# Channel-major x and output for a selective scan beside a sign-weight FFN, two states per scan, products added in groups of four states

**Profiler page.** The page is one execution under the profiler, slowest core; times in us unless marked ns, Lnnn a source line. Parts: engine busy times, 40 slices in busy tenths (PEclk is TensorE's granted clock), DMA queues, the critical chain, the costliest instruction groups (busy, mean ns, idle before and its releaser), DMA issues.

```text
span 4322.9 us, 76248 instructions; the slowest of 8 cores (4299.7 to 4322.9 us)
## 1 busy us (share of the span) xinstructions
PE 4002.9 (93%) x20224; PEld 1951.2 (45%) x20224; DVE 3888.9 (90%) x3369; ACT 2615.8 (61%) x4677; POOL 3798.7 (88%) x3054
## 2 busy tenths in 40 slices
PE   3787877699999999999999999999999999999999
PEld 2333433344544454444444445444454445544444
DVE  3898888699999999999989899999999999999997
ACT  4998776666547665466546665476654765445542
POOL 2888787599999998999989999889998999899997
PEclk8999998899999999999999999999999999999999
DMA  6998999977987778877798678887788777876776
GB/s 203 292 281 255 293 303 305 268 180 178 229 226 199 183 181 231 232 184 189 191 243 215 170 190 215 234 197 176 192 232 217 191 182 190 227 202 151 176 181 170
DMA packets 620396, 924.42 MB, mean 214 GB/s; under 512 B 109216, under 2 KB 371648, under 8 KB 615360
## 3 DMA queue, kind: packets, MB, share of 16 engines
q1 hardware_dynamic: 553872, 681.97, 51.1%
q0 software_dynamic: 64512, 234.91, 29.5%
q10 hardware_dynamic: 1584, 2.65, 0.2%
HBM read 566.78 MB, written 117.70 MB: 158 GB/s over the span
## 4 chain that ended last, share of the span: by engine, by line
PE 35%; DVE 20%; issue 16%; DMA 11%; POOL 9%; ACT 5%; SPq 3%; DVEq 1%; ACTq 0%; POOLq 0%
PE ps_f L443 31%; DVE ps_h L679 17%; POOL Bu L785 7%; DMA acc<-w_t 6%; ACT wr L584 2%; PE ps_z L413 2%; DMA ld<-w 1%; DVE w_t L700 1%; DMA wr<-scr_w 1%; SPq L831 1%; POOL acc L808 1%; ACT ps_h L618 1%; PE ps_m L394 1%; DMA scr_w<-wr 1%; POOL acc L800 1%
## 5 line engine op out<-in xcount | busy, mean ns | idle before, releaser
L785 POOL TENSOR_TENSOR Bu<-u,bct 128x512 f32<-128x512 f32 x2048 | 2396.4, 1210 | 233.7 <-DVE ps_h L679 194.0
L679 DVE TENSOR_TENSOR_SCAN ps_h<-ps_h,st,Bu 128x512 f32<-128x512 f32 x1536 | 1904.2, 1277 | 86.2 <-POOL Bu L785 46.3
L443 PE MATMUL ps_f<-hid,wr 128*128 128x512 bf16 x8192 | 1853.8, 384 | 137.4 <-ACT wr L584 106.6
L443 PE MATMUL ps_f<-xn,wr 128*128 128x512 bf16 x8192 | 1849.0, 383 | 115.3 <-ACT wr L584 82.8
L618 ACT ACTIVATE ps_h<-delta,negA 128x512 f32<-128x512 f32 x2048 | 1331.4, 682 | 506.1 <-DVE w_t L700 309.2
L443 PEld LDWEIGHTS ps_f<-hid,wr 128*128 128x128 fp8e4 x8192 | 802.8, 99 | 1093.9 <-issue 206.9
L443 PEld LDWEIGHTS ps_f<-xn,wr 128*128 128x128 fp8e4 x8192 | 792.8, 98 | 1110.5 <-issue 227.1
L700 DVE TENSOR_TENSOR w_t<-ps_h,bct 128x1024 f32<-128x1024 f32 x768 | 940.9, 1225 | 94.4 <-DMA acc<-w_t 14.2
L802 POOL TENSOR_TENSOR acc<-acc,w_t 128x1024 f32<-128x1024 f32 x288 | 677.6, 2353 | 19.8 <-DMA acc<-w_t 14.1
L679 DVE TENSOR_TENSOR_SCAN ps_h<-ps_h,Bu 128x512 f32<-128x512 f32 x512 | 601.7, 1215 | 53.2 <-POOL Bu L785 35.5
L602 ACT COPY st<-ps_h 128x2 f32<-128x2 f32 x768 | 119.0, 155 | 800.9 <-DVE w_t L700 517.9
(11 more groups left out here) (66 smaller groups left out, 1355.0 us busy)
## 6 DMA issues: line engine op xcount, KB each, us to landing
acc<-w_t POOLq DMA_DIRECT2D x448, 512.0 KB, 6.6
wr<-scr_w SPq DMA_DIRECT2D x896, 256.0 KB, 4.1
ld<-w SPq DMA_DIRECT2D x129, 512.0 KB, 9.5
ld<-x SPq DMA_DIRECT2D x98, 512.0 KB, 4.4
hid<-w SPq DMA_DIRECT2D x64, 512.0 KB, 9.2
scr_w<-wr SPq DMA_DIRECT2D x128, 256.0 KB, 10.0
xz<-x SPq DMA_DIRECT2D x128, 256.0 KB, 6.7
scr_z<-xz SPq DMA_DIRECT2D x128, 256.0 KB, 5.7
```

Source lines behind the costliest of these rows:

```text
L443: ins = pe.matmul(ps_f[:, b * 512:(b + 1) * 512], wslot(m)[:, i * 128:(i + 1) * 128], rhs, start=(i == 0 and (j < NJ or q == 0)), stop=(i ...
L679: dve.tensor_tensor_scan(bank, bank, Bu[:, b * TT:(b + 1) * TT], first, ALU.mult, ALU.add).then_inc(s_scan, 1)
L785: pool.tensor_tensor(Bu[:, b * TT:(b + 1) * TT], u_t[:, :], bct[:, n * TT:(n + 1) * TT], ALU.mult).then_inc(s_Bu, 1)
```

**Timings so far.**

- time, runs before: 4317.22 and 4937.01 us (median 4627.12)
- the profiled execution: 4323.99 us
- its span, slowest core: 4322.9 us (cores 4299.7 to 4322.9)
- busy: PE / DVE / POOL / ACT: 4002.9 / 3888.9 / 3798.7 / 2615.8 us
- granted TensorE clock, mean: 0.979 to 0.982
- DMA: 924.42 MB, mean 214 GB/s

**Computes.**

```python
xn = layernorm(x)                                    # x: (16, 2048, 2048) fp32
xz = einsum('btd,rd->btr', xn, W_xproj)              # 128 + 16 + 16 rows
delta_r, B_mat, C_mat = xz[..., :128], xz[..., 128:144], xz[..., 144:]
delta = softplus(einsum('btr,dr->btd', delta_r, W_dt) + b_dt)
A = -exp(A_log)                                      # (2048, 16)
dA = exp(delta[..., None] * A)
Bu = delta[..., None] * B_mat[:, :, None, :] * xn[..., None]
h_t = dA_t * h_{t-1} + Bu_t                          # scan over 2048 tokens, 16 states a channel
y_t = sum(h_t * C_t, axis=-1)                        # over the 16 states
attn = y + xn * D_param
hidden = relu(einsum('bsd,hd->bsh', xn, sign(up_weight)) * up_scale)   # 8192 wide
ffn = einsum('bsh,dh->bsd', hidden, sign(down_weight)) * down_scale * output_scale
return x + attn + ffn
```

**Patch.** x is also given in channel-major order (xt), and the output is written channel-major and transposed on the host, so x and the output meet the scan's results without a transpose: all fp32 transposes, dx and the copy f of the FFN result are gone. DVE joins x * D_param and x in one instruction, and adds the scaled FFN result straight from PSUM in another. POOL adds both halves of the sum to that tile. A scan goes over a pair of states in one instruction of 1024 columns: dA is zero in the first column of each state, and ACT writes the carried state's start value into the first column of Bu. Bu is made for two states by one instruction. The products go into groups of four states; two DMAs add a group of 128x2048 each, and of the last group POOL first adds the two pairs, and a third DMA adds the 128x1024 result. The FFN has three PSUM banks where it had two. In the first token tile, DVE and POOL do the additions without DMA.

```diff
+        def gslot(s, i):
+            return w_t[:, ((3 * s + i) % 2) * 2048:((3 * s + i) % 2 + 1) * 2048]
+
+        def pair_bank(P):
+            return ps_h[:, (P % 2) * 1024:(P % 2 + 1) * 1024]
+
+        def by_state(t):
+            return t.rearrange("p (n t) -> p n t", n=2)
...
+        def group_free(G):
+
+            s, i = divmod(G, 3)
             if s < NDC:
+                return (s_padd, 4 * s + 2 * i + 2) if i < 2 else (s_acc0, 2 * s + 1)
             return s_dadd[i], 16 * (s - NDC + 1)
...
-                s, o = divmod(h - 43, 32)
-                if o == 0 and 0 <= s < STEPS:
-                    if s < NDC:
-                        pe.wait_ge(s_acc0, s + 1)
-                    else:
-                        pe.wait_ge(s_halves, s - NDC + 1)
-                    pe.wait_ge(s_dx, s + 1)
-                    pe.wait_ge(*z_free)
-                    src = [dx[:, :]] + [aslot(s)[:, i * TT:(i + 1) * TT]
-                                        for i in range(4 if s < NDC else 2)]
-                    for i, a in enumerate(src):
-                        for b in range(4):
-                            ins = pe.matmul(ps_z[:, b * 128:(b + 1) * 128],
-                                            a[:, b * 128:(b + 1) * 128], idf[:, :],
-                                            start=(i == 0 and b == 0),
-                                            stop=(i == len(src) - 1),
-                                            is_transpose=True, skip_group_check=True)
-                    ins.then_inc(s_zT, 1)
-                    z_free = (s_zadd, s + 1)
...
+                s, o = divmod(h + 33, 32)
                 if o == 0 and 0 <= s < STEPS:
                     c = s % NDC
                     act.wait_ge(s_dmm, s + 1)
                     if s >= 2:
                         act.wait_ge(s_u, s - 1)
+                        act.wait_ge(s_dA, 3 * PPS * (s - 1))
                     act.activation(dslot(s), ps_m[:, :], AF.Exp,
                                    bias=bdt_sb[:, c:c + 1]).then_inc(s_sp, 1)
                     act.wait_ge(s_sp, s + 1)
                     act.activation(dslot(s), dslot(s), AF.Ln, bias=1.0).then_inc(s_delta, 1)
+                    if s // NDC % SEQ:
+                        act.wait_ge(s_delta, s + 1)
+                        act.activation(dA0[:, (s % 2) * N:(s % 2 + 1) * N],
+                                       negA[:, c * N:(c + 1) * N], AF.Exp,
+                                       scale=dslot(s)[:, 0:1]).then_inc(s_dA0, 1)
...
-                s, o = divmod(h - 13, 32)
-                if o == 0 and 0 <= s < STEPS:
-                    act.wait_ge(s_xc[s % 2], 16 * (s // 2 + 1))
-                    if s:
-                        act.wait_ge(s_zT, s)
-                    act.activation(dx[:, :], xslot(s), AF.Identity,
-                                   scale=dpar_sb[:, s % NDC:s % NDC + 1]).then_inc(s_dx, 1)
-
...
                 P, o = divmod(h + 5, 4)
-                if o == 0 and 0 <= P < NPOS // 2:
-                    s, n = divmod(2 * P, N)
-                    if n == 0:
-                        act.wait_ge(s_delta, s + 1)
+                if o == 0 and 0 <= P < NP + 2:
                     if P >= 2:
                         act.wait_ge(s_w, P - 1)
-                        if carries((P - 2) // 128):
-                            act.wait_ge(s_st, carry_no(2 * (P - 2) + 1))
+                    if P >= 2 and carries((P - 2) // 128):
+                        col = 2 * (P - 2) % (NDC * N)
+                        act.copy(st[:, col:col + 2],
+                                 by_state(pair_bank(P - 2))[:, :, TT - 1]).then_inc(s_st, 1)
+                        act.wait_ge(s_st, carry_no(P - 2))
+                if o == 0 and 0 <= P < NP:
+                    s, j = divmod(P, PPS)
+                    if j == 0:
+                        act.wait_ge(s_delta, s + 1)
                     for e in range(2):
-                        a = (2 * P + e) % LA
-                        col = (s % NDC) * N + n + e
-                        act.activation(ps_h[:, a * 512:(a + 1) * 512], dslot(s), AF.Exp,
+                        col = 2 * P % (NDC * N) + e
+                        act.activation(pair_bank(P)[:, e * TT + 1:(e + 1) * TT],
+                                       dslot(s)[:, 1:TT], AF.Exp,
                                        scale=negA[:, col:col + 1]).then_inc(s_dA, 1)
+                    act.copy(by_state(pair_bank(P))[:, :, 0], cv_sb[:, 3:5]).then_inc(s_dA, 1)
+                    if s // NDC % SEQ:
+                        k, c = divmod(s, NDC)
+                        if j == 0:
+                            act.wait_ge(s_u, s + 1)
+                            act.wait_ge(s_cp, carried_steps(s))
...
+                        for e in range(2):
+                            n = 2 * j + e
+                            o = P % LB * 1024 + e * TT
+                            act.activation(Bu[:, o:o + 1], bct[:, n * TT:n * TT + 1], AF.Identity,
+                                           scale=uslot(s)[:, 0:1],
+                                           bias=dA0[:, (s % 2) * N + n:(s % 2) * N + n + 1]
+                                           ).then_inc(s_put, 1)
...
-                g, o = divmod(h, 2)
-                if o == 0 and 0 <= g < NPOS:
-                    s, n = divmod(g, N)
+                P, o = divmod(h, 4)
+                if o == 0 and 0 <= P < NP:
+                    s, j = divmod(P, PPS)
                     k, c = divmod(s, NDC)
-                    dve.wait_ge(s_dA, g + 1)
-                    dve.wait_ge(s_Bu, g + 1)
-                    first = 0.0
+                    b = P % LB
+                    dve.wait_ge(s_dA, 3 * P + 3)
+                    dve.wait_ge(s_Bu, P + 1)
                     if k % SEQ:
-                        dve.wait_ge(s_st, carry_no(g - 256))
-                        first = st[:, c * N + n:c * N + n + 1]
-                    a, b = g % LA, g % LB
-                    bank = ps_h[:, a * 512:(a + 1) * 512]
-                    dve.tensor_tensor_scan(bank, bank, Bu[:, b * TT:(b + 1) * TT], first,
+                        dve.wait_ge(s_put, N * (carried_steps(s) - 1) + 2 * j + 2)
+                    bank = pair_bank(P)
+                    dve.tensor_tensor_scan(bank, bank, Bu[:, b * 1024:(b + 1) * 1024], 0.0,
                                            ALU.mult, ALU.add).then_inc(s_scan, 1)
...
+                    if j < 2:
+                        to = aslot(s)[:, j * 1024:(j + 1) * 1024]
+                        if j == 0 and s >= 2:
+                            dve.wait_ge(s_y, s - 1)
+                    else:
+                        i = j // 2 - 1
+                        to = gslot(s, i)[:, j % 2 * 1024:(j % 2 + 1) * 1024]
+                        if j % 2 == 0 and 3 * s + i >= 2:
+                            dve.wait_ge(*group_free(3 * s + i - 2))
...
+                    dve.wait_ge(s_scan, P + 1)
+                    dve.tensor_tensor(to, bank, bct[:, (16 + 2 * j) * TT:(18 + 2 * j) * TT],
+                                      ALU.mult).then_inc(s_w, 1)
+
+                s, o = divmod(h - 26, 32)
+                if o == 0 and 0 <= s < STEPS:
+                    c = s % NDC
+                    dve.wait_ge(s_xc[s % 2], 16 * (s // 2 + 1))
+                    dve.wait_ge(s_xt[s % 2], 16 * (s // 2 + 1))
+                    dve.scalar_tensor_tensor(tslot(s), xslot(s), dpar_sb[:, c:c + 1], tslot(s),
+                                             ALU.mult, ALU.add).then_inc(s_t, 1)
+
...
                 for s in o_add_at.get(h, ()):
-                    dve.wait_ge(s_fT, s + 1)
+                    c = s % NDC
+                    m = s // NDC * UPT + NJ + 4 * c + 3
+                    b = turn[m] % NFB
+                    dve.wait_ge(s_mm, m + 1)
                     dve.wait_ge(s_zf[s % 2], 16 * (s // 2 + 1))
-                    dve.tensor_tensor(zslot(s), zslot(s), ps_z[:, :],
-                                      ALU.add).then_inc(s_oadd, 1)
+                    if s == 0:
+                        dve.wait_ge(s_ds, 1)
+                    dve.scalar_tensor_tensor(zslot(s), ps_f[:, b * 512:(b + 1) * 512],
+                                             dsos[:, c:c + 1], zslot(s),
+                                             ALU.mult, ALU.add).then_inc(s_oadd, 1)
...
+                    pool.tensor_tensor(uslot(s), dslot(s), xslot(s), ALU.mult).then_inc(s_u, 1)
+                    if s // NDC % SEQ:
+                        c = s % NDC
+                        q = carried_steps(s)
+                        d0 = dA0[:, (s % 2) * N:(s % 2 + 1) * N]
+                        pool.wait_ge(s_dA0, q)
+                        pool.wait_ge(s_st, carry_no(PPS * (s - NDC) + 7))
+                        pool.tensor_tensor(d0, d0, st[:, c * N:(c + 1) * N],
+                                           ALU.mult).then_inc(s_cp, 1)
+
+                P, o = divmod(h + 12, 4)
+                if o == 0 and 0 <= P < NP:
```

(185 more changed lines are left out.)

171 lines of the change are left out of this document (48 added, 123 removed).

**Predicted.** PE, DVE and POOL were nearly full, none alone deciding; POOL's 30 us plus handshakes would set a 31.3 us step. Saving 0.8 us over 112 steps (90 us) and perhaps 20 us in the first tile took 4317 to about 4210 us, range 4070 to 4350.

**Effect.** The edit cost 4.9% of the run time.

The changed kernel took 4528 to 4535 us in seven runs and 4596 us in an eighth, the kernel before 4317 to 4352 us: a ratio of 1.049, with a 95% interval of 1.042 to 1.057. The forecast was 4210 us.

The account below looks back on a forecast made before the run.

Parts of the forecast that it names:

- DVE's two additions stay as they are: DVE, each step: its two additions keep their cost, while fewer scan starts take its load from 30 to 29 us.
- POOL's load, about 30 us a step, sets the new step: POOL, each step: barely gains, stays at about 30 us, and with handshakes gives a step of about 31.3 us.
- TensorE sheds 2.25 us a step: PE, each step: loses all fp32 transposes, 140.1 us in 2000 us, or 2.25 us from about 31.4 us.
- A scan of two states takes about 2.4 us: DVE, scan of 1024 columns: about 2.4 us where two scans of 1277 ns stood, about 1 us a step less.
- Three tiny instructions on ACT, about 4 us a step, for which it has room: ACT: loses dx and f, gains three tiny instructions a pair, about 4 us a step, and has room for that.
- A step of 31.3 us instead of 32.1 us: Steps after the first tile: 0.8 us less in each of 112 steps, 90 us in all.
- The way to the other side: ACT's chain and the 1 MB additions: Scan coupling and 1 MB additions (about twice 6.7 us) cost 2 us a step net: 4440 us; slower by over 2%: 0.13.
- The first token tile gains perhaps 20 us: First token tile: smaller gains from fewer short DMA packets, perhaps 20 us.

**Why the prediction was wrong.**

The main cause of the measured loss is one DVE instruction a step. The change moved the addition of x*D_param from an operand in PSUM to two operands in SBUF, and so it waits for POOL, which is at work most of the time. It took 3683 ns in the mean over 128 steps where the addition of before took 681 ns, and each of the 128 ended 0.55 to 0.56 us after the end of a POOL instruction. In a kernel in which ACT makes the product and DVE only adds it, with nothing changed but the place of the product, from SBUF to PSUM, the addition fell from 3469 to 677 ns and the kernel from 4560 to 4318 us. With the instruction left out of the changed kernel it took 4219 us, against 4530 us for the kernel as changed.

Point by point:

- **DVE's two additions stay as they are.** This is the step that failed. It was read from the two additions of before, 681 and 678 ns, which both had one operand in PSUM. One of the new ones has too (743 ns); the other takes both operands from SBUF. Counted at 681 ns, it was short by 3.0 us a step, 384 us over 128 steps, and the kernel lost over 200 us where it was to gain 107 us. The signs were there: both operand tiles of the instruction are SBUF tiles, and the trace of the kernel before had POOL busy for 92% of 1500 to 2500 us.
- **Waits that a duration hides.** A count of busy time takes a duration for work. The instruction on 8 of its 512 columns still took 3143 ns, and the addition of 512 columns with one operand in PSUM took 677 ns in all; by either, over three quarters of the 3683 ns is a wait, though the profile books no idle time ahead of it.
- **POOL's load, about 30 us a step, sets the new step.** POOL's busy time fell from 3799 to 3618 us (Bu for two states took 2219 ns where two took 2 x 1210 ns), and it stood idle for 789 us ahead of Bu until a scan had ended, where that was 194 us before. POOL did not bind: while DVE's addition waits for POOL, POOL runs out of free Bu buffers, and then stands still until DVE has scanned again. DVE and POOL take turns in that part of the step instead of overlapping.
- **TensorE sheds 2.25 us a step.** The transposes went, but PE's busy time fell from 4003 to 3875 us only, 1.0 us a step. The sum had added the rows of the transposes as if nothing overlapped them, while PE's matmul rows of before add up to 4173 us for 4003 us busy. And PE, with gaps now, had a granted clock of 0.947 of 2.4 GHz in the mean where it had been 0.98: a matmul of the FFN took 230 ns of busy time instead of 226 ns (1888.1 us over 8192), 62 us in all. This is a consequence and not the cause: with the addition alone left out, the time fell by 310 us, and the granted clock was 0.960 to 0.968.
- **A scan of two states takes about 2.4 us.** It took 2.29 us where two took 2.55 us. Right, and somewhat better than that.
- **Three tiny instructions on ACT, about 4 us a step, for which it has room.** Mis-sized: two start values at 378 ns and a copy at 142 ns are 0.90 us a pair, 7.2 us in each of the 96 steps that carry a state and 5.1 us in the mean of all 128. And room on ACT was not the question (it was busy for 66% of the span), but their place between a product and the scan after next. With the product in PSUM, DVE waited 182 us for start values and 48 us for the copy, and leaving the start values out gave 66 us.
- **A step of 31.3 us instead of 32.1 us.** Counted from the first scan of the second tile to the end, 112 steps, the kernel before took 32.7 us a step, the changed one 34.3 us, the one with the product in PSUM 32.4 us, and the one without the addition 31.5 us. So the shorter step was there once the wait was gone, but with the addition back, its operand in PSUM, only 0.3 us of it was left, and the first tile (below) took that away: the kernel with the product in PSUM took 0.998 of the time before, interval 0.993 to 1.002. What holds its step, apart from the 66 us of the start values, stays open; it also has one FFN bank fewer than the changed kernel.
- **The way to the other side: ACT's chain and the 1 MB additions.** The side was right but not the mechanism: that the kernel got slower, as this rival had it, was not by its path. 1 MB landed in 8.1 us and not in twice 6.7 us; DVE waited 57 us for the additions in the whole span (14 us before) and 58 us for start values. ACT's chain was a second limit, seen once the first was gone; no run tried smaller additions.
- **The first token tile gains perhaps 20 us.** It lost instead: the first scan of the second tile started at 694.5 us, where that of before started at 663.3 us (the profiled cores; 686 to 697 us against 643 to 663 us over all). This is not the loss above: without the addition of x*D_param it started at 683 to 696 us too. In that tile DVE does one addition more a step, with both operands in SBUF as well. DVE's groups of the kernel after, 0 to 703 us:

```profile
L686 DVE TENSOR_TENSOR acc<-acc,w_t 128x2048 f32<-128x2048 f32 x16 | 51.4, 3213 | 0.0
...
L689 DVE TENSOR_TENSOR acc<-acc 128x1024 f32<-128x1024 f32 x16 | 33.5, 2092 | 1.7
```

The 2048-column addition took 43.7 us in all before, so these two add 41 us, of which 33.5 us are the new one. That they are what the tile lost is likely but not shown; no run left them out.

**What to carry to other kernels.**

When a change moves an operand of a DVE instruction from PSUM to SBUF, count its SBUF operands: with two of them, beside a POOL busy for 80% of the span, 0.7 us of work took 3.7 us here, and the same addition with one operand in PSUM took 677 ns in every instance. Such a wait stands inside the duration and shows as busy time. A wide spread of one form's durations gives it away (767 to 5065 ns with both operands in SBUF, 676 to 679 ns with one in PSUM), and so do nearly the same duration on 8 columns and ends that always follow those of the other engine by the same time. And before two instructions are made into one that needs more inputs at once, lay out the small instructions ahead of it: here 0.9 us a pair on ACT was part of the next limit.

**What the runs showed of the hardware.**

- The wait outlasted several POOL instructions. DVE's addition of x*D_param that started at 2522.93 us, 0.90 us after the start of a Bu multiplication of 2.39 us on POOL, did not get in when that ended, but after POOL's next addition too, and ended 4.19 us after its start. Of the 128 instances 100 ended behind the second of POOL's two additions to xq, after which POOL mostly had to wait for a scan; in 90 of them a Bu multiplication had ended in between, and POOL had gone on with a DMA issue and that addition. In 12 instances DVE got in at this same place, behind Bu. What decides between the two is not shown. The Trainium skill, "SBUF — State Buffer", section "SBUF: two separate sides", has whoever starts first, a DVE instruction with two SBUF inputs or a GpSimd instruction, hold the shared pair for its whole instruction while the other blocks; the block agrees with this trace, but in those 90 instances DVE was passed over by an instruction that POOL started after it.
- No such price shows on POOL: its two additions to xq took 1482 and 1728 ns in the mean beside DVE's addition, and 1468 and 1729 ns in the kernel without it.
- One SBUF operand was safe under the same load: the 1024 scans of the kernel after, with one operand in PSUM and one in SBUF, took 2278 to 2299 ns each, with POOL at 80% busy. The Trainium skill, "SBUF — State Buffer", section "Who interferes with whom", has the rule that a DVE instruction with at most one SBUF input, outside the two-port modes, does not contend with GpSimd. This trace agrees, and so do the 676 to 679 ns of the addition from PSUM.

```profile
L654 DVE TENSOR_TENSOR_SCAN ps_h<-ps_h,Bu x1024: 2278/2289/2299, 102.0 to 4504.2; 128x1024 f32<-128x1024 f32 x171
```

- An ACT instruction on a single column, with scale and bias read from SBUF, took 378 ns; a copy of two columns took 142 ns.
- An accumulating DMA of 1 MB landed in 8.1 us and one of 512 KB in the same kernel in 5.2 us: twice the bytes took 1.6 times as long.
